# Row maxima of a causal attention spread over its steps by columns instead of unit by unit

**Trace summary.** How to read it: one execution, slowest core, us unless ns; L and a number is a source line. 1 busy time by engine, 2 the same in 40 slices (tenths; PEclk the granted TensorE clock), 3 DMA queues, 4 the chain that set the end, 5 groups by cost and what they waited for, 6 DMA issues and landing times. The chain is left out here.

```text
span 3259.7 us, 73892 instructions
## 1 busy us (share of the span) xinstructions
PE 2836.3 (87%) x29085; PEld 1575.9 (48%) x29181; DVE 2666.8 (82%) x4034; ACT 2150.5 (66%) x3298; POOL 1375.6 (42%) x819
## 2 busy tenths in 40 slices
PE   3999888888888888879988998999799889988998
PEld 1233233332333333346655664676367646655664
DVE  4999888888477788469978996898699879978995
ACT  2377677676745667757756774777577657766774
POOL 0200432425224210056635662665366536645661
PEclk8699999999978999989999999999999999999999
DMA  3200001010000030011111111111011111111110
GB/s 108 67 2 2 2 8 30 8 31 1 20 19 1 8 77 2 2 43 34 34 41 41 34 34 42 40 34 55 20 41 34 55 27 34 34 48 33 34 40 20
DMA packets 62986, 101.11 MB, mean 31 GB/s; under 512 B 20450, under 2 KB 45216, under 8 KB 61472
## 3 DMA queue, kind: packets, MB, share of 16 engines
q1 hardware_dynamic: 62636, 96.26, 10.6%
HBM read 38.30 MB, written 7.34 MB: 14 GB/s over the span
## 5 line engine op out<-in xcount | busy, mean ns | idle before, releaser
L905 DVE TENSOR_REDUCE a_part<-ps 128x1 f32<-128x512 f32 (+3 forms) x1664 | 988.7, 653 | 203.3 <-PE ps L583 195.3
L881 ACT ACTIVATE a_Pb<-ps 128x1024 f32<-128x1024 f32 (+3 forms) x832 | 762.2, 974 | 360.4 <-PE ps L752 358.4
L1262 PE MATMUL ps<-early 128*128 128x512 f32 x1152 | 563.4, 623 | 100.8 <-DVE l_qn L1640 76.1
L1199 POOL TENSOR_TENSOR l_sine<-l_qn,stack 128x512 f32<-128x512 f32 x192 | 344.9, 1797 | 255.2 <-DVE l_qn L1640 247.7
L1223 POOL TENSOR_TENSOR l_weights<-l_weights,l_rcp 128x1024 f32<-128x1024 f32 x96 | 182.7, 1903 | 485.5 <-DVE l_rcp L1677 485.5
L1262 PEld LDWEIGHTS ps<-early 128*128 128x128 f32 x1152 | 207.3, 194 | 330.8 <-issue 146.5
L583 PE MATMUL ps<-stack,a_QS 48*128 48x512 bf16 x1024 | 302.8, 406 | 71.9 <-DMA a_QS<-pieces 33.3
L1627 DVE TENSOR_REDUCE l_bounded<-l_square 128x8 f32<-128x512 f32 x384 | 252.4, 678 | 109.3 <-ACT l_square L1475 90.1
L1475 ACT ACTIVATE l_square<-ps 128x512 f32<-128x512 f32 x384 | 228.5, 598 | 128.3 <-PE ps L1262 127.6
L1648 DVE TENSOR_TENSOR l_cosine<-l_qn,stack 128x1024 f32<-128x1024 f32 x192 | 289.6, 1508 | 4.1
L633 PE MATMUL ps<-a_Pb,V 128*32 128x256 f32 (+1 forms) x3968 | 280.7, 400 | 0.2 <-ACT a_Pb L881 0.2
(11 more groups left out here) (218 smaller groups left out, 5083.8 us busy)
## 6 DMA issues: line engine op xcount, KB each, us to landing
l_V_earlier<-l_V SPq DMA_DIRECT2D x96, 384.0 KB, 3.5
l_V_earlier<-l_V SPq DMA_DIRECT2D x96, 128.0 KB, 3.4
early<-in_L_ffn_Wqkv_dram SPq DMA_DIRECT2D x6, 1536.0 KB, 8.4
a_QS<-pieces SPq DMA_DIRECT2D x96, 64.0 KB
pieces<-a_piece SPq DMA_DIRECT2D x6, 512.0 KB, 2.6
pieces<-early SPq DMA_DIRECT2D x12, 256.0 KB, 2.6
a_KS<-pieces SPq DMA_DIRECT2D x48, 64.0 KB
l_w_o<-in_L_ffn_Wo_dram SPq DMA_DIRECT2D x6, 512.0 KB, 4.5
```

The source lines that it names most:

```text
L881: e.activation(Pb[:, n % 2, 2 * p:2 * p + 2, lo:CH], ps[:, 2 * p:2 * p + 2, lo:CH], ACT.Exp)\
L905: e.tensor_reduce(part[:, u % 2, column(h, qt), b:b + 1], bank[:, 0:width], AX.X, ALU.max)\
L1199: e.tensor_tensor(sine[:, :, 0:ROT], swap[:, :, ROT:LD], table[:, :, 0:ROT], ALU.mult).then_inc(s.rotated, 1)
L1262: e.matmul(ps[:, (V_BANK[T] if i == 2 else 0) + b, :], XS[:, T * P:(T + 1) * P], w_qkv[:, at:at + CH], start=True, stop=True).then_inc(s.v ...
```

**Old kernel.**

| what | value |
|---|---|
| median of 3 runs | 3276.45 us (3274.66 to 3277.28) |
| the profiled execution | 3261.48 us, span 3259.7 us |
| TensorE matmul busy | 2836.3 us (87%) |
| VectorE busy | 2666.8 us (82%) |
| ScalarE busy | 2150.5 us (66%) |
| GpSimd busy | 1375.6 us (42%) |
| block maxima, L905 on VectorE | 1664 instructions, 988.7 us busy |
| exponentials, L881 on ScalarE | 832 instructions, 762.2 us busy |

**Computes.**

```python
attn = softmax(einsum('bhqd,bhkd->bhqk', q, k) * scale)              # L0: every key
out = einsum('bhqk,bhkd->bhqd', attn, v) @ w_proj
...
h = silu(fp4_linear(x, w_gate)) * fp4_linear(x, w_up)                # L0 feed-forward, per token
x = fp4_linear(h, w_down)
...
scores = where(causal_mask, -inf, einsum('bhqd,bhkd->bhqk', q, k) / sqrt(dk))   # L1: keys <= query
weights = softmax(scores)
```

**Patch.** The blocks of the causal units (16 to 31) are laid on one even schedule from step 237 to step 397, by their columns with 80 added for each block; these are the steps that they took before. A unit's maxima can so be finished up to four units ahead of its exponentials, and no later than before. The full attention's blocks keep their places. The places where the sync engine loads the rotation tables and stacks a chunk follow the steps at which a unit's maxima are now complete.

```diff
+BLOCK_START = 80
...
+    causal = NU // 2
+    start_of = lambda u: first_step[u - 1] - LEAD
+    width_before = [0]
+    for u in range(causal, NU):
+        width_before.append(width_before[-1] + sum(BLOCK_START + x[3] for x in max_blocks(u)))
+    ahead = lambda u: min(start_of(causal) + (first_step[NU - 1] - first_step[causal - 1]) * width_before[u - causal]
+                          // width_before[-1], first_step[u] - LEAD)
     for u in range(1, NU):
         blocks = list(enumerate(max_blocks(u)))
-        at, until = first_step[u - 1] - LEAD, first_step[u] - LEAD
+        at, until = start_of(u), first_step[u] - LEAD
+        if u >= causal:
+            at, until = ahead(u), min(ahead(u + 1) if u + 1 < NU else until, until)
         for k, x in blocks:
             step = at + k * (until - at) // len(blocks)
             (plan[step] if step >= 0 else start).append((u, k, x))
...
-                tables_after = {max(u for u in range(NU) if first_step[u] <= step_of(c, 48)): c for c in range(NC)}
-                stack_after = {min(u for u in range(NU) if first_step[u] >= step_of(c, 62)): c for c in range(NC)}
+                complete = {u: n + LEAD for n, u in completes.items()} | {0: 0}
+                tables_after = {max(u for u in range(NU) if complete[u] <= step_of(c, 48)): c for c in range(NC)}
+                stack_after = {min(causal + NG * c - 2, *(u for u in range(NU) if complete[u] >= step_of(c, 62))): c for c in range(NC)}
```

**Estimate beforehand.** TensorE and VectorE were taken to bound the kernel together from 885 to 1345 us. 31 us saved in the late steps less 11 us paid in the light ones gave 20 us, so 3256 us, range 3234 to 3273.

**After the run.** Change in run time: -1.0%.

The changed kernel takes 3248.19 us (median of 4, 3244.55 to 3250.16), the kernel before 3276.86 us (median of 4): 28.7 us less, a ratio of 0.990 with a 95% interval of 0.9884 to 0.9916. Repeated later on another occasion beside the kernel before, it took 3243.73 against 3278.65 us, a ratio of 0.9896 (0.9877 to 0.9914).

The account below looks back on a forecast made before the run.

Parts of the forecast that it names:

- the main cause: Causal steps: some 26,000 columns, about 45 full blocks, move from the last 104 steps to the first 16; gain 20 us.
- VectorE and TensorE bound the stretch together: From 885 to 1345 us both engines bound the kernel: PE busy 401 of 460 us, DVE 376.
- The price of a block where it arrives: First 16 steps, VectorE idle: a block costs PE an estimated 0.25 us of its 0.413, 11 us in all.
- The price where it leaves: Last 104 steps: a block costs VectorE 0.684 us, 31 us in all, if VectorE sets the pace there.
- The first 40 steps behind the light ones: After the first 16 steps, up to step 293: about 2,070 columns a step before, about 2,060 after; no gain counted.
- The new wait: Chunk 3's maxima start at step 329: operands 15 us later and gain only 5 us would give 3287 us; slower 0.08.

**Why the prediction was right.**

The forecast was 3256 us, 20 us faster, within 3234 to 3273; measured were 3248.19 us, 28.7 us faster. The direction and the main cause hold, and so do the two prices of the sum. Two terms of 10 to 16 us that it put at nothing have opposite signs and nearly cancel; that the sum came so close is in part luck.

**The main cause.** The time is gained because maxima were moved into 16 steps in which VectorE stood idle, and so out of later steps in which it was crowded. With an even schedule that includes those steps, and chunk 3's maxima started at step 335, the kernel took 3233.07 us; with one that leaves them light it took 3263.55 us: 30.5 us for the fill. Smoothing the chunk borders without the fill was worth 10 us against the kernel before (3273.68 us there). The changed kernel gives some 12 us of these 40 back through one new wait, which leaves about the 28.7 us measured.

**That VectorE and TensorE bound the stretch together** held. Relieving VectorE of 140.5 us of the causal maxima shortened the kernel by 50 to 55 us, and multiplying each of the 640 causal blocks twice on TensorE lengthened it by 28 us. VectorE alone would have given nearly all of the 140.5 us in the one case; TensorE alone was expected to cost 80 us or more in the other. Beside the two engines, part of either result is the waits for transfers and TensorE's granted clock.

**The price of a block where it arrives**, 11 us for about 45 full blocks, was right: the light steps 237 to 253 took 57.7 us where they had taken 47.8 and 47.1, 10 us more. In the kernel that leaves them light they took 47.7.

**The price where it leaves**, VectorE's own 0.684 us a block and 31 us in the last 104 steps, was right for the stretch as a whole. Steps 293 to 397 took 318.0 and 324.8 us before and 302.2 us in both profiles of the changed kernel, 15.8 to 22.6 us less, with a new wait of 15.7 us in them: without it, 31 to 38 us, for 32.3 us of VectorE's time moved away. But it is not one price. From step 352 on, 6.4 us of VectorE's time went and the kernel gained only 3.0 to 3.7 us. From 293 to 352, where blocks had been crowded at the chunk borders (3,170 columns a step in steps 293 to 301, 2,900 in 337 to 349), 25.9 us went and the gain, without the wait, is 28 to 35 us.

**The first 40 steps behind the light ones were taken to be neutral**, since their columns hardly change (about 2,070 a step before, 2,110 after). That was the first term missed: they took 140.2 and 143.2 us before and 130.7 and 129.6 in the changed kernel, 10 to 14 us less. Before, the mean hid 32 wide blocks packed into the four steps of unit 19, and rows that were ready only three steps ahead of their use. PE waited 6.1 and 7.3 us for the rows of unit 17, and its clock stood at 0.50 and 0.52, near 1.2 GHz, in the ten microseconds around it. In the 50 us around it the mean clock went from 0.83 to 0.97 with the change, and PE's busy time from 38.5 to 44.6 us. Taking that one wait away in the kernel before, by stacking chunk 2 later in the sync engine's list, gave only 6 us (0.9979), since GpSimd, which needs the pieces stored before it goes on, then stood 37.3 us and held PE for 5.6.

**The new wait** was the second term missed. The prediction named it as the way to a slower time, and the sum counted nothing for it: the operands of chunk 3 would be ready about when its maxima start, some 33 us after the copy of K. It came, 15.7 and 15.6 us in the two profiles of the changed kernel. PE reached the maxima 28.5 us after that copy (1106.1 to 1134.6 us), and the operands had landed only after 44.2 us (1150.3); 5.7 us of it go with the loads of the next stage, which follow right behind them. Starting those maxima at step 335 brought the wait to 3.3 us and the kernel to 3233.07 us. It did not turn the result, because the late steps gave their 31 us and the first 40 steps gave 10 to 14 more.

**The sync engine's list** was not in the sum at all. With chunk 2 stacked where the kernel before does it, the changed schedule took 3282.52 us, slower than before: VectorE waited 32.7 us at once for a transfer of rows queued behind a stack that waited for GpSimd. This line of the change adds little by itself, and without it the rest gains nothing.

The Trainium skill, "Perfetto Trace Analysis", section "Optimization Strategy", advises to interleave regimes whose most-contended engine differs. The traces agree: VectorE's 10.8 busy us of 45 became 31.1, at a cost of 10 us there, and filling these steps was worth 30.5 us net.

**Open.** TensorE's mean granted clock from 885 to 1345 us was 0.92 in both profiles of the changed kernel and 0.90 and 0.88 before; how much of the gain runs through it, no run separates. Counting each block alike, four in every step, was 12 to 21 us better than counting columns (3227.53 us, and 3226.89 with the later loads held until the operands had landed). Some of it is the shorter wait, and it cost 4 us less in the light steps (53.4 against 57.7); for the rest, that two blocks at each of two places in a step suit a ring of three banks, a kernel with 3.92 and 4.13 blocks a step (3230.73 us) points that way but is within the spread.

**What to carry to other kernels.**

Look for a stretch in which a co-limiting engine is idle, and price moved work stretch by stretch. At the place that it enters it cost here 10 us for 31.6 us of VectorE's time; at the place that it leaves it was worth from half of its duration, in evenly loaded steps, to all of it, in crowded ones. An average of load over a stretch hides its peaks: 40 steps with the same mean gave 10 to 14 us. When one producer runs ahead, follow everything that its results queue behind: a list on the sync engine, in order, can turn 28 us of gain into a loss, and the operands of the next chunk become the next wait. Two profiles of the kernel before are worth having: here the first differed from the second by 9 us in one stretch.

**What was not expected of the hardware.**

A 6.1 us wait of PE went with a clock of 0.50 in the ten microseconds around it, so such a wait can cost more than its length: with waits of 6.1 and 7.3 us gone, chunk 0 was 6.6 and 9.6 us shorter. An added 640 matmuls on a PE shown busy 87% of that stretch cost only 28 us, 0.044 us each, while the mean granted clock rose from 0.90 and 0.88 to 0.95. The busy share alone does not tell what added work costs.
